# Ten tables picked in two float32r parts instead of six in three bfloat16 parts, in a program without loops

**Trace summary.** One profiled execution on the slowest core, in us unless ns is written; L12 is line 12 of the kernel. 1 busy time (PEld: TensorE's weight loads), 2 busy tenths in 40 slices (PEclk: granted clock), 3 DMA queues, 4 the chain that ended last, 5 costly groups with the idle time before them and its releaser, 6 DMA issues.

```text
span 442.3 us, 10626 instructions
## 1 busy us (share of the span) xinstructions
PE 341.7 (77%) x4158; PEld 298.2 (67%) x4158; DVE 253.6 (57%) x678; ACT 169.9 (38%) x364; POOL 313.0 (71%) x330
## 2 busy tenths in 40 slices
PE   0465699888698987888788886888888986856396
PEld 0354589777577875777677784787877885746295
DVE  1683896658365672848465573747645672526133
ACT  2243735263224531454234531444332632453132
POOL 5774777777777777777777777777777777777700
PEclk9995989999989998999999997999989999997579
DMA  5555853432244222442244222532233212222200
GB/s 105 160 157 147 203 117 68 94 75 63 53 83 98 60 53 53 90 88 61 53 84 93 61 53 53 95 86 58 53 73 76 60 50 52 61 53 55 53 9 1
DMA packets 23936, 33.84 MB, mean 77 GB/s; under 512 B 8776, under 2 KB 17345, under 8 KB 23918
## 3 DMA queue, kind: packets, MB, share of 16 engines
q0 software_dynamic: 10432, 21.39, 22.7%
q1 hardware_dynamic: 13486, 12.21, 10.1%
HBM read 33.56 MB, written 0.01 MB: 76 GB/s over the span
## 4 chain that ended last, share of the span: by engine, by line
POOL 63%; issue 22%; SPq 5%; DMA 4%; PE 4%; DVE 1%; POOLq 0%; ACT 0%; DVEq 0%
POOL rows L348 62%; SPq L288 4%; DMA idx<-in_ids 3%; PE pre L694 1%; PE gram L739 1%; POOL rows L355 1%; DMA rows<-in_table,idx 1%; PE turned L723 0%; PE pre L691 0%; PE small L703 0%; POOLq L159 0%; PE picked L834 0%; DVE dots L651 0%; DVE blocks L388 0%; POOLq L361 0%
## 5 line engine op out<-in xcount | busy, mean ns | idle before, releaser
L348 POOL DMA_INDIRECT rows<-in_table,idx x320 | 307.1, 960 | 105.3 <-issue 96.9
L681 PE MATMUL picked<-onehot,parts 125*128 125x256 bf16 x1080 | 139.6, 288 | 25.5 <-DVE onehot L571 16.4
L681 PEld LDWEIGHTS picked<-onehot,parts 125*128 125x128 bf16 x1080 | 109.2, 103 | 45.7 <-DVE onehot L571 16.6
L375 DVE COPY vecs<-turned 128x512 f32<-128x512 f32 x48 | 49.6, 1034 | 122.0 <-PE turned L723 121.9
L723 PE MATMUL turned<-ident,rows 128*128 128x128 f32 x342 | 52.0, 287 | 44.1 <-DMA rows<-in_table,idx 43.2
L571 DVE TENSOR_SCALAR onehot<-idh,rowid 125x256 bf16<-125x256 f16 x360 | 76.8, 302 | 1.6
L723 PEld LDWEIGHTS turned<-ident,rows 128*128 128x128 f32 x342 | 39.4, 145 | 53.5 <-DMA rows<-in_table,idx 30.0
L388 DVE COPY blocks<-gram 27x216 f32<-27x216 f32 x128 | 49.2, 384 | 40.3 <-PE gram L739 37.4
L739 PE MATMUL gram<-vecs 128*59 128x54 f32 x2048 | 64.8, 224 | 3.6 <-ACT vecs L375 1.4
L739 PEld LDWEIGHTS gram<-vecs 128*59 128x59 f32 x2048 | 60.8, 139 | 9.3 <-issue 4.7
L388 ACT COPY blocks<-gram 27x216 f32<-27x216 f32 x128 | 42.1, 329 | 55.2 <-PE gram L739 53.6
(11 more groups left out here) (55 smaller groups left out, 148.6 us busy)
## 6 DMA issues: line engine op xcount, KB each, us to landing
idb<-in_picked_ids SPq DMA_DIRECT2D x15, 375.0 KB
rows<-in_table,idx POOLq DMA_INDIRECT x326, 2.6
table<-in_table SPq DMA_DIRECT2D x6, 500.0 KB
rows<-in_dense SPq DMA_DIRECT2D x16, 64.0 KB
w1p<-in_w_pairs SPq DMA_DIRECT2D x1, 702.0 KB
w1d<-in_w_dense SPq DMA_DIRECT2D x1, 512.0 KB
w2s<-in_w SPq DMA_DIRECT2D x1, 512.0 KB
idx<-in_ids SPq DMA_DIRECT2D x16, 13.0 KB
```

The lines of the kernel that those rows point to most:

```text
L348: pool.indirect_dma_start(rows[s][:, v, :], None, tables[f], bass.IndirectOffsetOnAxis(ap=idx[s][:, f:f + 1], axis=0),).then_inc(rows_land ...
L375: copy(dst, src).then_inc(turned_kept[bank], 1)
L681: product = nc.tensor.matmul(picked[b][:, 0:WIDTHS[k]], parts[k][:, c, a, :], onehot[k][:, c, :], start=begins, stop=ends)
```

**Timings so far.**

- time, median of 3 (lowest, highest): 446.43 us (445.91, 446.81)
- the profiled execution's own time, its span: 444.14 us, 442.3 us
- TensorE (PE) busy: 341.7 us, 77%
- GpSimd (POOL) busy: 313.0 us, 71%
- VectorE (DVE) busy: 253.6 us, 57%
- ScalarE (ACT) busy: 169.9 us, 38%
- DMA: 33.84 MB, 77 GB/s in the mean
- mean granted clock of TensorE: 0.942 of full speed
- the chain that ended last: POOL 63%, issue 22%, SPq 5%, DMA 4%, PE 4%

**Reference program.**

```python
e = jnp.stack([tbl_0[ids[:, 0]], ..., tbl_25[ids[:, 25]]], axis=1)      # 2048 x 26 x 128
sd = jnp.einsum('bfd,bd->bf', e, dense)
ss = jnp.einsum('bfd,bgd->bfg', e, e)
pairs = ss[:, iu, ju]                                                   # 325 of them, f < g
h = jnp.concatenate([dense, sd, pairs, dense], axis=1)
h = jnp.maximum(h @ W_top1 + b_top1, 0.0)                               # 512
h = jnp.maximum(h @ W_top2 + b_top2, 0.0)                               # 256
y = h @ W_top3
```

**Change tried.** The program is written out for all 16 tiles. Ten tables are picked (the six of 1,000 rows and four of 1,250) and 16 are gathered, but for tiles 0 and 1, which gather 20. Each picked table is held in two float32r parts: ScalarE rounds the table to float32r, VectorE subtracts. The one-hot matrices are float32r, compared from the int32 indices with no cast, in half tables and four buffers. A stream of picks runs on over all rounds, cut into six gaps a tile. `vecs` has three buffers, so picks are copied straight from PSUM to it and not by `picks`. ScalarE copies all turned banks; VectorE keeps three of eight quadrants of the pair products in place of four. Gathered rows go to one ring of 19 buffers, and all indices are loaded at once.

```diff
-PICKED = [25, 0, 7, 15, 16, 21]
-SPLIT = 3
+PICKED = [25, 0, 7, 15, 16, 21, 1, 2, 6, 9]
+PARTS = 10
+PARTS_OF = [SMALL_ROWS // ROWS_PER_PART] * SMALL_TABLES + [PARTS] * (NP - SMALL_TABLES)   # 8 x6, 10 x4
+EXTRA = [4, 0, 0, 0, 0, 0, 0, 0]
+STREAM = [(r, i, c) for r in range(ROUNDS_IN_ALL) for i in range(NP - EXTRA[r]) for c in range(PARTS_OF[i])]
+UNIT_BUFFERS = 4
+FIRST_SHARES = [16, 16, 16, 8, 0, 16]
+SHARES = [0, 6, 8, 8, 4, 18]
+ROW_BUFFERS = 19
+LANDINGS = 10
-        vecs = [sb(f"vecs{s}", [P, P, SLOTS]) for s in range(2)]
+        vecs = [sb(f"vecs{b}", [P, P, SLOTS]) for b in range(3)]
-        onehot = [sb(f"onehot{k}", [ROWS_PER_PART, PARTS, WIDTHS[k]], BF16) for k in range(NP)]
-        parts = [sb(f"parts{k}", [ROWS_PER_PART, PARTS, SPLIT, P], BF16) for k in range(NP)]
-        picks = sb("picks", [P, NP, WIDE])
+        onehot = [sb(f"onehot{b}", [ROWS_PER_PART, PARTS // 2, WIDE], F32R) for b in range(UNIT_BUFFERS)]
+        parts = [sb(f"parts{i}", [ROWS_PER_PART, PARTS_OF[i], 2, P], F32R) for i in range(NP)]
+        # gpsimd
+            for n, (t, v, g) in enumerate(GATHERS):
+                if n >= ROW_BUFFERS:
+                    pool.wait_ge(turned_full, GATHERS[n - ROW_BUFFERS][2] + 1)
+                f = ORDER[v]
+                pool.indirect_dma_start(
+                    rows[:, n % ROW_BUFFERS, :], None, tables[f],
+                    bass.IndirectOffsetOnAxis(ap=idx[:, t, f:f + 1], axis=0),
+                ).then_inc(rows_landed[g % LANDINGS], 16)
+        # scalar
+            def split_first(i):
+                act.wait_ge(table_landed[i], 32)
+                nc.scalar.copy(parts[i][:, :, 0, :], table[i]).then_inc(first_kept, 1)
+            def keep_picked(n):
+                ...
+                for s in range(2):
+                    src = picked[n % 2][:, 0:len(members), s, :].rearrange("p v (j q) -> p v j q", j=4)
+                    last = nc.scalar.copy(by_batch(vecs[(2 * r + s) % 3][:, :, low:low + len(members)]), src)
+                last.then_inc(picked_kept, 1)
+            def slot(t):
+                keep_pairs(t - 1)
+                keep_turned(t, 0)
+                keep_turned(t, 1)
+                keep_ended(t, GAP_A)
+                ...
+                relu_h1(t - 1)
+                keep_turned(t, 2)
+                keep_turned(t, 3)
+                keep_ended(t, GAP_B, GAP_C)
+                ...
+                for g in range(4, len(groups_of(t))):
+                    keep_turned(t, g)
+                keep_ended(t, GAP_D)
+                keep_gram(act, nc.scalar.copy, t, ACT_QUADRANTS, gram_kept_act)
+                ...
+                pack(t)
+                keep_ended(t, GAP_E)
+                keep_held(t, GAP_E)
+        # vector
+            def split_last(i):
+                ...
+                nc.vector.tensor_tensor(parts[i][:, :, 1, :], table[i],
+                                        parts[i][:, :, 0, :].bitcast(F32), ALU.subtract).then_inc(last_kept, 1)
+            def build(u):
+                ...
+                if u >= UNIT_BUFFERS:
+                    dve.wait_ge(onehot_used, u - UNIT_BUFFERS + 1)
+                half = PARTS_OF[i] // 2
+                for c in range(half):
+                    at = h * half + c
+                    last = nc.vector.tensor_scalar(onehot[u % UNIT_BUFFERS][:, c, :], idb[n % IDS_BUFFERS][0:ROWS_PER_PART, i % 2, :],
+                                                   rowid[i][:, at:at + 1], None, ALU.is_equal)
+                last.then_inc(onehot_ready, 1)
+            for t in range(1, TILES):
+                ...
+                for u in range(built, built_before_l3(t)):
+                    build(u)
+                ...
+                layer3(t - 1)
+                ...
+                for u in range(max(built, built_before_l3(t)), built_before_gram(t)):
+                    build(u)
+                keep_blocks(t)
+                if t < LAST:
+                    fold(t)
+        # tensor
+            def pick(t, gap):
+                for at in range(*gap_range(t, gap)):
+                    ...
+                    if c == 0 and i == couple_members(n)[0] and n >= 2:
+                        pe.wait_ge(picked_kept, n - 1)
+                    if c % half == 0:
+                        pe.wait_ge(onehot_ready, u + 1)
+                    ...
+                    for a in range(2):
+                        last = nc.tensor.matmul(dst, parts[i][:, c, a, :], onehot[u % UNIT_BUFFERS][:, c % half, :],
+                                                start=(c == 0 and a == 0), stop=(c == PARTS_OF[i] - 1 and a == 1))
+                    if c % half == half - 1:
+                        last.then_inc(onehot_used, 1)
+            def slot(t):
+                turn(t, 0)
+                turn(t, 1)
+                pick(t, GAP_A)
+                layer1(t - 1)
+                turn(t, 2)
+                turn(t, 3)
+                pick(t, GAP_B)
+                ...
+                layer2(t - 1)
+                pick(t, GAP_C)
+                for g in range(4, len(groups_of(t))):
+                    turn(t, g)
+                pick(t, GAP_D)
+                grams(t)
+                pick(t, GAP_E)
+                turn_pairs(t)
+            first_slot()
+            for t in range(1, LAST):
+                slot(t)
+            last_slot()
```

More of the change, by code:

```diff
@@ L36 @@
 F32 = mybir.dt.float32
-BF16 = mybir.dt.bfloat16
-F16 = mybir.dt.float16
+F32R = mybir.dt.float32r
 I32 = mybir.dt.int32
@@ new lines @@
+UNITS = [(r, i, h) for r in range(ROUNDS_IN_ALL) for i in range(NP - EXTRA[r]) for h in range(2)]
+UNIT_AT = {u: n for n, u in enumerate(UNITS)}
+UNIT_BUFFERS = 4
+STAGES = 3
+EVEN_ROWS = 112
+COUPLES = [(r, j) for r in range(ROUNDS_IN_ALL) for j in range((NP - EXTRA[r] + 1) // 2)]
+COUPLE_AT = {c: n for n, c in enumerate(COUPLES)}
+IDS_BUFFERS = 2
+GAP_Z, GAP_A, GAP_B, GAP_C, GAP_D, GAP_E = range(6)
+GAPS = 6
+FIRST_SHARES = [16, 16, 16, 8, 0, 16]
+SHARES = [0, 6, 8, 8, 4, 18]
+PICK_AT = [0]
+for _t in range(TILES_IN_ALL):
+    for _share in (FIRST_SHARES if _t == 0 else SHARES):
+        PICK_AT.append(min(PICK_AT[-1] + _share, len(STREAM)))
@@ new lines, with gap_range, half_of, couple_members @@
+GROUP = 4
+ROW_BUFFERS = 19
+LANDINGS = 10
+def gap_range(t, gap):
+    return PICK_AT[t * GAPS + gap], PICK_AT[t * GAPS + gap + 1]
+def half_of(i, c):
+    return int(c >= PARTS_OF[i] // 2)
+def couple_members(n):
+    r, j = COUPLES[n]
+    return [i for i in (2 * j, 2 * j + 1) if i < NP - EXTRA[r]]
+def couples_ending(t, gap):
+    first, last = gap_range(t, gap)
+    ends = []
+    for at in range(first, last):
+        r, i, c = STREAM[at]
+        n = COUPLE_AT[r, i // 2]
+        if i == couple_members(n)[-1] and c == PARTS_OF[i] - 1:
+            ends.append(n)
+    return ends
@@ new lines, in units_used, with built_before_l3, built_before_gram, units_through @@
+def units_used(t, gap):
+    at = gap_range(t, gap)[0]
+    if at == len(STREAM):
+        return len(UNITS)
+    r, i, c = STREAM[at]
+    return UNIT_AT[r, i, half_of(i, c)]
+def built_before_l3(t):
+    return min(units_used(t, GAP_B) + UNIT_BUFFERS, len(UNITS))
+def built_before_gram(t):
+    return min(units_used(t, GAP_D) + UNIT_BUFFERS, len(UNITS))
+def units_through(n):
+    r, j = COUPLES[n]
+    return UNIT_AT[r, couple_members(n)[-1], 1] + 1
+def groups_of(t):
+    items = list(range(1 + len(GATHERED) + EXTRA[t // 2]))
+    return [items[k:k + GROUP] for k in range(0, len(items), GROUP)]
@@ L133, in pair_rows @@
+FIRST_GROUP = [sum(len(groups_of(k)) for k in range(t)) for t in range(TILES_IN_ALL + 1)]
+GATHERS = [(t, v, FIRST_GROUP[t] + g) for t in range(TILES_IN_ALL) for g, group in enumerate(groups_of(t))
+           for v in group if v > 0]
+GATHER_AT = {(t, v): n for n, (t, v, _) in enumerate(GATHERS)}
+LANDED_BY = [sum(1 for (_, _, g) in GATHERS if g <= group and g % LANDINGS == group % LANDINGS)
+             for group in range(FIRST_GROUP[-1])]
 def pair_rows():
@@ L256, in dlrm_tower, with by_batch, shifted_of, keep_gram @@
         stored = sem("stored")
[L258 to L269, removed]
+        WEIGHT_DMAS = 4
+        LAST = TILES - 1
+        def by_batch(v):
+            return v.rearrange("p (q j) v -> p v j q", j=4)
+        def shifted_of(first, last):
+            flat = dots[:, :, :].rearrange("p a b -> p (a b)")
+            return bass.AP(tensor=flat.tensor, offset=flat.offset + SLOTS + first * (SLOTS + 1),
+                           ap=[list(flat.ap[0]), [SLOTS + 1, last - first], [SLOTS, SHIFTS]])
         def on_all(v):
             return bass.AP(tensor=v.tensor, offset=v.offset, ap=[[0, P], list(v.ap[0])])
+        def keep_gram(eng, copy, t, quadrants, kept):
+            for n in range(FILLS):
+                eng.wait_ge(gram_full, t * FILLS + n + 1)
+                if n == 0 and t > 0:
+                    eng.wait_ge(dots_ready, t)
+                for j in quadrants[n % 2]:
```

(218 more changed lines are left out.)

567 lines of the change are left out of this document (161 added, 406 removed).

**After the run.** Slower: a run takes 7.4% more time than it did.

The changed kernel takes 477.86 us (median of 4, 476.51 to 483.40), the kernel before, run beside it, 446.17 us (445.78 to 446.81): a ratio of 1.074, 95% interval 1.070 to 1.079. It is 31.7 us slower where 43 us less were forecast.

What follows compares the result with a forecast made beforehand. GpSimd's gathers bound the kernel before; after, TensorE and VectorE feeding each other were to set the pace. About 55 us until tile 0 is through, 14 slots of 23.5 (329), less 5, plus 24 for the last tile: 403 us, 384 to 430.

Steps and rivals of the forecast that it cites:

- Gathers stop being the limit: On GpSimd: 16 gathers a tile take 20 us, where 20 gathers took 25, so GpSimd stops being the limit.
- The work of the two other engines: TensorE comes to 22.3 us a tile; VectorE to 18 to 20 us a tile with folds and copies.
- some microseconds of either are lost: 23 to 24.5 us a tile: TensorE and VectorE feed each other over four one-hot buffers while the fold holds VectorE: 23 to 24.5 us a tile.
- The fourteen slots: Middle of the sum: 14 slots of 23.5 us (329), less 5 us where the stream of picks runs out.
- Float32r picks at the bfloat16 rate: On TensorE: a float32r pick of 256 columns costs 0.128 us like bfloat16, 11.3 us a tile where 9.2 were.
- The feared other side: On TensorE: float32r products cost 0.236 us like float32, 32 us a tile, about 530 us; any slowdown got 0.10.
- Compares near 0.28 us: On VectorE: 44 compares a tile with four-byte words near 0.28 us each, 12.5 us a tile.
- The first tiles: Start of the sum: about 55 us until tile 0 is through, as before; then slots of 23.5 us.

**Why the prediction was wrong.**

**The main cause.** VectorE builds the one-hots in a fixed order for which four half-table buffers are too few. In each round of two tiles, 54.4 us, TensorE stands 7.6 us waiting for one-hots or for copies of pair products that VectorE reaches late, while VectorE itself stands 7.2 us in front of layer 3 in one of the two tiles and 3.5 in the other. To free SBUF for more buffers, three of the four larger tables were left out, their picks reading the fourth one's rows; that kernel took 470.8 us. With eight one-hot buffers, four index buffers and layer 3 moved behind the compares, and nothing else changed from there, the round took 46.8 us, TensorE was busy 44.0 of 46 us, and the kernel took 422.6 us. Either part alone gives less: the buffers 20 us (450.9), the move in the changed kernel with all its tables 8 us (470.1). The one-hot and the index buffers were only raised together. The trace of the changed kernel speaks for the one-hot ones: from 150 to 380 us every wait of VectorE for indices is followed by one for layer 2, 1.5 to 3.5 us long, so it delays nothing there.

**Gathers stop being the limit: right.** 264 gathers in place of 326, and GpSimd now waits for TensorE. The work of the two other engines was forecast well too. For TensorE 22.3 us a tile were forecast; once the waits were gone it was busy 22.4 us of a tile of 23.4, where tiles of 23.5 were forecast. For VectorE 18 to 20 us were forecast; it was busy 18.4 in the changed kernel.

**The step that failed: "some microseconds of either are lost: 23 to 24.5 us a tile".** The prediction named the very link, four one-hot buffers while the fold holds VectorE, and then gave it 1.2 us a tile over TensorE's busy time, a number that no row carried. It was 3.8 us of waits a tile. What wasn't done is to walk the order: in the gap after the products of pairs the one-hots at hand last TensorE 2.7 to 3.4 us, while copies, fold and the next half table hold VectorE for 5.2 to 5.4; and before that a VectorE that has filled its buffers stands waiting for layer 2. The fourteen slots took 391.5 us where 324 were forecast, 67 of the 75 us between forecast and time. They divide so: 36 us in tiles 4 to 13, where this step is the cause (with the waits gone these ten slots took 233.8 us, and 235 were forecast), 26 in tiles 1 to 3, where it has a part (below), and 5 in tile 14.

**Float32r picks at the bfloat16 rate: a size that was off.** They took 0.149 us of busy time where 0.128 was taken over. With bfloat16 in their place, in the same schedule, they took 0.133, and the kernel came 9 us lower, at 468.8. In the kernel without the waits, and with a granted clock of 1.00 from 110 to 360 us, float32r picks took 0.134 in that stretch, against 0.144 in the same stretch of the changed kernel. So part of the excess is the data type and part goes with the waits and the clock. The feared other side, float32r as dear as float32, didn't come. It was also priced too low, for layer 2 has four products of 256 columns a tile and its row counts eight instructions: a float32 product took 0.47 us, not 0.236. And the prediction's own sum with 32 us a tile gives 522 us, not 530.

**Compares near 0.28 us: right.** They took 0.29 (194.2 us for 664), and 0.29 too when only their output was made bfloat16, against 0.21 before with both sides of two bytes. The Trainium skill, "VectorE: DVE Perf Modes", section "What auto-detection actually checks", states that one of the faster modes asks that every tensor be 16-bit; by that rule these numbers agree.

**The first tiles: missed.** Tile 0 was through at 57.0 us where 55 were forecast, but the slot of tile 1 took 38.9 us, and tiles 1 to 3 together 96.9 where 70.5 were forecast. In them four more tables are loaded, rounded and split, for which the sum had no term, and VectorE stands up to 8.4 us for indices. With three of those tables left out the three slots took 85.5 us, 11 less; since tile 0 ended 5 us later in that kernel, it gained 7. With eight one-hot and four index buffers and layer 3 moved as well they took 71.1, so most of the rest is again the buffers and the order.

**The rest of the new design: better than assumed.** It was given no term of its own. With only six tables picked the new program took 430.7 us, 14 us less than the kernel before: the slots of tiles 1 to 13 took 24.2 us each instead of 25.2. Which part of the design wins this, the two parts for three, the ring of rows or the order without loops, no run tells.

**What to carry to other kernels.**

When the slowest engine is relieved, the next limit need not be another engine's busy time. Here it was a pair of engines that feed each other in a fixed order. For each small ring of buffers between two of them, work out from the rows how long the producer is held elsewhere (here copies, fold and one half table, 5.2 to 5.4 us) and whether what is filled lasts the consumer as long (here 2.7 to 3.4 us). And an operation that waits for the consumer, like layer 3 here, belongs behind the work that could be done meanwhile; but the move pays fully only with buffers free to take that work: 8 us alone, 28 us on top of eight buffers.

**What the runs showed of the hardware.**

A short wait of TensorE can cost more than its length. From 110 to 360 us the changed kernel has five waits of 2.5 us for a one-hot, one in each round, and each is followed by a stretch at half clock; here in windows behind the fourth, which ends at 286.07 us (the column before the last two is the granted clock):

```profile
287.80:290.80 3.00, 3.00 (x16) 3.00 (x15) 3.00 (x13) 0.80 (x3) 0.09 (x1) 0.50 0.00 0
291.00:293.00 2.00, 2.00 (x19) 2.00 (x18) 1.06 (x5) 1.66 (x2) 1.70 (x2) 1.00 0.29 83
```

The granted clock is 0.50 (1.2 of 2.4 GHz) for 3 us: 16 instructions in 3 us, against 19 in 2 us at full clock. That is 1.5 us a round beside the 7.6 of waiting. Behind the waits of 2.00 us at 206.9, 261.4, 315.8 and 370.2 us the clock stays 1.00, and so it does behind the sixth of 2.5 us, at 394.9, so the length of the wait alone doesn't tell. In the kernel with eight buffers and layer 3 moved, whose waits are 1.1 us at most, the clock is 1.00 from 110 to 360 us. The half clock is no cause of the loss, though: the kernel before, with waits for rows of up to 2.8 us, had it as much (mean granted clock 0.942, and 0.946 after). The Trainium skill, "TensorE: Matmul & The Clock Gate", section "What's actually happening", says that the throttled state is the default and that activity releases it; by that rule the traces agree.

The gathers' saving in bytes was spent elsewhere. The software queue moved 17.32 MB after the change and 21.39 before, but the hardware queues 18.97 and 12.21: indices copied to all partitions are 38 transfers of 256 KB (9.7 MB) where they were 15 of 375 KB (5.6 MB), and the four larger tables come on top. In all it is 36.97 MB instead of 33.84.
